# A spectral layer and a Walsh-Hadamard layer: storing the image between them in 128-partition transfers

**Profile.** The page is one execution under the profiler, slowest core; times in us unless marked ns, Lnnn a source line. Parts: engine busy times, 40 slices in busy tenths (PEclk is TensorE's granted clock), DMA queues, the critical chain, the costliest instruction groups (busy, mean ns, idle before and its releaser), DMA issues.

```text
span 1054.6 us, 18722 instructions; the slowest of 8 cores (1042.4 to 1054.6 us)
## 1 busy us (share of the span) xinstructions
PE 864.2 (82%) x7876; PEld 708.0 (67%) x7876; DVE 528.0 (50%) x712; ACT 651.8 (62%) x697; POOL 324.7 (31%) x210
## 2 busy tenths in 40 slices
PE   2788740466996887899999997897688799999996
PEld 0333310465663887799999996564688699999996
DVE  0211120133455455477777776545356377777774
ACT  0122110123765774899999984565675699999992
POOL 0000011100000000577777776000000377777773
PEclk9899975778999999899999999999899899999998
DMA  8999999956996997044444465997798044444444
GB/s 198 282 280 273 271 199 209 207 115 151 206 206 118 249 225 214 21 160 160 160 161 160 160 181 156 205 204 156 198 232 240 11 141 160 160 160 160 160 161 140
DMA packets 87810, 190.09 MB, mean 180 GB/s; under 512 B 11152, under 2 KB 14768, under 8 KB 85680
## 3 DMA queue, kind: packets, MB, share of 16 engines
q1 hardware_dynamic: 77376, 170.87, 59.8%
q0 software_dynamic: 4224, 16.78, 8.0%
q10 hardware_dynamic: 6128, 1.25, 0.7%
HBM read 120.44 MB, written 68.44 MB: 179 GB/s over the span
## 4 chain that ended last, share of the span: by engine, by line
PE 53%; DMA 13%; ACT 6%; DVE 4%; issue 1%; SPq 1%; ACTq 0%; DVEq 0%
PE psum L730 13%; PE psum L755 12%; PE psum L746 10%; DMA normed<-image 6%; PE psum L677 6%; PE psum L737 6%; ACT image L767 3%; PE psum L715 3%; PE psum L648 3%; DMA gathered<-x 3%; DMA sign<-x 1%; DMA soft<-x 1%; ACT image L815 1%; ACT along_w L831 1%; DMA xin<-x 1%
## 5 line engine op out<-in xcount | busy, mean ns | idle before, releaser
L867 POOL TENSOR_TENSOR soft<-soft,sign 128x1024 f32<-128x1024 f32 x64 | 137.5, 2149 | 517.0 <-ACT soft L835 517.0
L551 POOL TENSOR_TENSOR freq<-soft 128x512 f32<-128x512 f32 x128 | 160.4, 1275 | 5.0
L715 PE MATMUL psum<-mix,image 128*128 128x128 f32 x1024 | 128.3, 291 | 25.2 <-DVE image L944 20.1
L755 PE MATMUL psum<-wht_full,along_h 128*128 128x128 f32 x1024 | 136.2, 288 | 10.2 <-DVE along_h L991 10.1
L715 PEld LDWEIGHTS psum<-mix,image 128*128 128x128 f32 x1024 | 126.1, 207 | 27.2 <-DVE image L944 22.0
L730 PEld LDWEIGHTS psum<-wht_full,gathered 128*128 128x128 f32 x992 | 120.4, 198 | 24.5 <-issue 24.1
L755 PEld LDWEIGHTS psum<-wht_full,along_h 128*128 128x128 f32 x1024 | 129.0, 201 | 11.6 <-issue 11.6
L730 PE MATMUL psum<-wht_full,gathered 128*128 128x128 f32 x992 | 129.7, 286 | 0.9 <-ACT gathered L838 0.9
L838 ACT ACTIVATE gathered<-image 128x1024 f32<-128x1024 f32 x62 | 127.1, 2049 | 0.0
L746 PE MATMUL psum<-wht_full,freq 128*128 128x128 f32 x1024 | 125.8, 276 | 0.0
L746 PEld LDWEIGHTS psum<-wht_full,freq 128*128 128x128 f32 x1024 | 120.1, 193 | 0.5 <-issue 0.4
(11 more groups left out here) (75 smaller groups left out, 1120.4 us busy)
## 6 DMA issues: line engine op xcount, KB each, us to landing
image<-x SPq DMA_DIRECT2D x16, 2048.0 KB, 27.2
resid<-normed SPq DMA_DIRECT2D x63, 512.0 KB, 3.8
y<-resid SPq DMA_DIRECT2D x63, 512.0 KB, 3.0
normed<-image SPq DMA_DIRECT2D x24, 1024.0 KB, 10.0
xin<-x SPq DMA_DIRECT2D x80, 256.0 KB, 7.3
image<-w_re POOLq DMA_DIRECT2D x4, 2048.0 KB, 21.2
image<-w_im POOLq DMA_DIRECT2D x4, 2048.0 KB, 21.3
gathered<-x SPq DMA_DIRECT2D x16, 256.0 KB, 7.8
```

Source lines behind the costliest of these rows:

```text
L551: engine.tensor_tensor(freq[:, i % 2, s], part[:, :, 0], part[:, :, 1], op).then_inc(freq_made, 1)
L715: mm = pe.matmul(psum[:, bank + q // 4, P * (q % 4):P * (q % 4) + P], image[:, at:at + P], k["mix"][:, :], start=True, stop=True)
L755: mm = pe.matmul(psum[:, bank + o, W * r + P * s:W * r + P * s + P], along_h[:, s, o, r::2], k["wht_full"][:, :], start=True, stop=True)
L867: pool.tensor_tensor(part, part, sign[:, i % 2, :], ALU.mult).then_inc(soft_made, 1)
```

**Old kernel.**

- time, median of 2: 1059.99 us (1059.93 to 1060.05)
- the profiled execution: its time, its span: 1056.37 us, 1054.6 us
- TensorE (PE) busy: 864.2 us, 82%
- ScalarE (ACT) busy: 651.8 us, 62%
- VectorE (DVE) busy: 528.0 us, 50%
- HBM traffic: 120.44 MB read, 68.44 MB written
- stores of the normalised image: 48: 24 of 1024 KB, 8 of 512 KB, 16 of 256 KB
- reads of it in the layer stage: 64 of 512 KB
- issue of the first image's stores: 340.24 us, for 67.36 us

**Reference program.**

```python
x_ft = rfft2(x)                                    # 16 x 64 x 256 x 256, float32
top = einsum('bixy,ioxy->boxy', x_ft[:, :, :16, :16], w1)
bot = einsum('bixy,ioxy->boxy', x_ft[:, :, 240:, :16], w2)
h = gelu(irfft2(top and bot in place) + einsum('oi,bixy->boxy', conv_w, x) + conv_b + x)
x1 = group_norm(h, 32 groups) * gn_w + gn_b        # the normalised image
f = fwht(fwht(x1, axis=-1), axis=-2)
f = einsum('oc,bchw->bohw', Wq, f)                 # 64 x 64 over channels
f = sign(f) * maximum(abs(f) - T, 0)
y = ifwht(ifwht(f, axis=-1), axis=-2) + x1
```

**Change tried.** The internal tensor in HBM that holds the normalised image has the row half ahead of the channel now, so that its first two axes follow the 128 partitions of the SBUF image. A piece is stored by one transfer of 128 partitions in place of two of 64 (upper half first, then lower), with the same contiguous run per partition. A layer step's two channels are read back by two transfers of 64 partitions, one per row half, where one of 128 partitions did it. The semaphore counts follow: 16 in place of 32 per stored piece, 32 in place of 16 per step read. Bytes and the size of every contiguous run are unchanged.

```diff
@@ -425,8 +425,8 @@
 
     ahead, order, used = schedule()
     x_c = x.rearrange("b c (f r) w -> b c f (r w)", f=2)
-    normed_c = normed_dram.rearrange("b c (f r) w -> b f c (r w)", f=2)
-    normed_r = normed_dram.rearrange("b (s o) (p r) w -> b s p o (r w)", p=P, o=2)
+    normed_c = normed_dram.rearrange("b f c r w -> b (f c) (r w)")
+    normed_r = normed_dram.rearrange("b f (s o) (p r) w -> b s f p o (r w)", p=HALF, o=2)
     y_r = y_out.rearrange("b (s o) (p r) w -> b s p o (r w)", p=P, o=2)
     with ExitStack() as ctx:
         def sb(name, shape, dtype=FP32):
@@ -595,20 +595,20 @@
                     if s == 0:
                         sp.wait_ge(first_half_normed, b + 1)
                     part = slice(UNIT * SPILL_FROM[s], UNIT * last)
-                    for f in (1, 0):
-                        sp.dma_start(normed_c[b, f, :, part], image[C * f:C * f + C, part]).then_inc(spilled[s], 16)
+                    sp.dma_start(normed_c[b, :, part], image[:, part]).then_inc(spilled[s], 16)
                 if b + 1 < batch:
                     load_kept(sp, b + 1)
 
                 for s in range(SPILLS):
-                    sp.wait_ge(spilled[s], 32 * b + 32)
+                    sp.wait_ge(spilled[s], 16 * b + 16)
                 for s in range(STEPS + 1):
                     if s < STEPS:
                         if not is_last(b, s):
 
                             sp.wait_ge(y_stored[s % 2], 16 * (b * (STEPS // 2) + s // 2 + 1))
-                        sp.dma_start(layer_input(b, s).rearrange("p (o q) -> p o q", o=2),
-                                     normed_r[b, s]).then_inc(r_in[s % 2], 16)
+                        for f in range(2):
+                            sp.dma_start(layer_input(b, s)[HALF * f:HALF * f + HALF].rearrange("p (o q) -> p o q", o=2),
+                                         normed_r[b, s, f]).then_inc(r_in[s % 2], 16)
                     if s >= 1:
 
                         result = layer_input(b, s - 1).rearrange("p (o q) -> p o q", o=2)
@@ -809,7 +809,7 @@
                         act.wait_ge(*in_psum(b, "mix", i))
                         if i in SPILL_FROM:
 
-                            act.wait_ge(spilled[SPILL_FROM.index(i)], 32 * b + 32)
+                            act.wait_ge(spilled[SPILL_FROM.index(i)], 16 * b + 16)
                         got = slot_cols(slot).rearrange("p (r t m) -> p t r m", t=2, m=P)
                         put = image[:, UNIT * i:UNIT * i + UNIT].rearrange("p (r t m) -> p t r m", t=2, m=P)
                         act.activation(put[:, 0], got[:, 0], ACT.Copy).then_inc(half_copied, 1)
@@ -966,7 +966,7 @@
                     if step >= 3:
 
                         i, slot = step - 3, SLOT_OF["inv_w"]
-                        dve.wait_ge(r_in[i % 2], 16 * (b * (STEPS // 2) + i // 2 + 1))
+                        dve.wait_ge(r_in[i % 2], 32 * (b * (STEPS // 2) + i // 2 + 1))
                         begin = 0
                         if is_last(b, i):
                             begin = 2 * W
@@ -1001,7 +1001,7 @@
 
         spectrum = nc.dram_tensor("spectrum", [batch, C, NY, NP], FP32, kind="Internal").ap()
         mixed_modes = nc.dram_tensor("mixed_modes", [TILES, NX, 2, 3 * batch, YS * HALF_O], FP32, kind="Internal").ap()
-        normed = nc.dram_tensor("normed", [batch, C, H, W], FP32, kind="Internal").ap()
+        normed = nc.dram_tensor("normed", [batch, 2, C, HL, W], FP32, kind="Internal").ap()
         psum = ctx.enter_context(nc.psum_tensor("psum", [P, 8, 512], FP32))
         t = {
             "image": sb("image", [P, HL * W]),
```

**After the run.** New time over old: 0.9733, so faster.

The changed kernel takes 1031.57 us (median of 11 runs, 1028.7 to 1044.2) beside 1060.58 us for the kernel before; the ratio is 0.9733, interval 0.9709 to 0.9757, which is a gain of 2.7% or about 28 us. Some executions show a lower granted clock on the cores of one die and take longer; each ratio here compares undisturbed executions alone, while medians are over all. The profiled execution has a span of 1030.9 us where the one before had 1054.6 us. TensorE is still the bound.

The account below looks back on a forecast made before the run. With the store's wait nearly gone, TensorE was to set the mix; it was already busy throughout the layer loop. Up to 12 us off two mixes, counted as 9, read-back nothing: 1060 - 9 = 1051 us, range 1041 to 1062.

Parts of the forecast that it names:

- the 64-partition form is slow: Mix store: large 64-partition transfers were thought slow, 234 GB/s at DMA share 0.95; pooled into 128 partitions, about 270.
- small halves in quick alternation move more: Mix store before the change: where pieces are small and the two halves alternate quickly, 295 GB/s at share 0.88.
- the read-back in halves would hide: Layer loop: two 64-partition reads of 256 KB a step; even twice the 3.8 us latency should hide; counted as nothing.
- The strongest way to a slower kernel: Mix: wide store falls to the loads' 205 GB/s, 82 us instead of 67 per image, about 1088 us; slower by over 2%: 0.04.
- the case that HBM holds the rate: Mix store: if HBM, not the transfer form, limits it, nothing moves and the time stays at 1060 us; no separate chance.
- the start of the stage: First image's mix: 4.2 of TensorE's 10.0 us idle were said to stay, leaving some 6 us per image on the store.
- The 12 us counted for two images: Mix: up to 6 us of TensorE idle time per image removed once the store keeps up, 12 us in all.
- the ScalarE chain at the start: Mix: expected to keep some of the 12 us, so that 9 us were counted.
- The new rate: Mix store as one 128-partition transfer: 270 GB/s or so, with the wait nearly gone and TensorE setting the stage.
- a need of 260: Mix: at 2.0 us of TensorE per 512 KB unit, the store must move about 260 GB/s to stay out of the way.
- The chance of a gain over 2%: Whole kernel: faster by over 2% was given 0.04, within 2% 0.92.

**Why the prediction was wrong in size, and where it was right.**

**The main cause.** Each piece of the normalised image had been stored as two transfers, each confined to one half of the 128 partitions. Such a store moved about 246 GB/s of busy DMA time, too little to stay ahead of TensorE (its pace without pauses, 1.88 us for a unit of 512 KB, asks for about 278), so ScalarE waited to overwrite the image and TensorE ran dry. A store that reaches over all partitions moves about 420, ScalarE's wait for stores falls from 34.3 to 6.8 us over both images, and the mix stage falls from 74.0 to 60.3 us per image. With the layout and the read-back as changed, and the store put back into halves alone, the kernel was back at the time of before (ratio 1.0025, 0.9967 to 1.0083, TensorE idle 25.9 us in the mix). With the same two transfers of the same size, one on the odd and one on the even partitions, it took 1034.25 us beside 1065.93 (0.9687, 0.9618 to 0.9757, idle 6.3 us), and each transfer then wrote the same HBM addresses as one of the kernel before. So it is the span over the partitions, not the layout, the read-back, the addresses in HBM or the size of a transfer.

The Trainium skill, "SBUF — State Buffer", section "Door 1: The DMA port swizzle", says that partitions 0 to 63 reach only 8 of SBUF's 16 DMA ports and 64 to 127 the other 8, and gives 196 GB/s for 64 partitions against 328 for 128 at 1 MiB. The runs agree with it in direction, with 246 against about 420 GB/s of busy time, and so does the odd and even split at 419, which by that map reaches all 16 ports; no run here sees the ports themselves.

**Where it was right.** The forecast of 1051 us (1041 to 1062) named this mechanism: the 64-partition form is slow, ScalarE's wait for the store starves TensorE, and TensorE's own pace becomes the limit. Its sign that small halves in quick alternation move more, 295 GB/s at a share of 0.88, held in part: the old form in pieces of one unit moved 309 GB/s of busy time and gained 1.3%. It also held that the read-back in halves would hide, and it did: 3.9 us to land in place of 3.8, TensorE busy 99.99 of 100 us in a stretch of the layer stage, 235.6 us from the second image's first layer step to the end in both kernels. The strongest way to a slower kernel, that the wide store falls to 205 GB/s, did not come (its own terms give 1089 us for it, not the 1088 written), nor the case that HBM holds the rate: stores reached 442 GB/s in a window of 4 us on this core.

**What failed is the size: 9 us forecast, about 28 measured.** Three steps of the sum went wrong, and a rate beside it.

- Of TensorE's 10.0 us of waits in the first image's mix, 4.2 were called the start of the stage and kept. They were not. The timeline puts that 4.23 us pause at 357 to 361 us, 17 us into the stage and after 128 records, behind a store that had been in the chain of waits from 348.66 to 359.59 us; the start is a separate wait of 2.6 us for the normalising line. The table of waits gives the longest wait without its place, and nothing in it showed the place. All five pauses went, but for 0.2 us in the second image: 10 us per image in place of 6, or 8 us more over both.
- The busy time was taken as fixed, and the clock left out. After a long pause the granted clock fell, to 0.67 in the window 400 to 404 us, though TensorE was busy all through it. Its busy time in the mix fell from 128.3 to 120.3 us with the pauses: 8 us over both images that no count of idle time contains. Some 6.5 us of it are clock: four pauses of 2.8 to 4.2 us were each followed by 16.2 us for 128 records that take 14.56 us at full clock. What the last 1.5 us are was not separated. A sign was there before the change, in a mean of 291 ns for a matmul whose median was 275; of that excess 7 ns stay (mean 282 after, median 275), with the slow start of each mix.
- The 12 us counted for two images were cut to 9 because the ScalarE chain at the start was thought to keep some. The wait at the start is the same 2.6 us as before and was never in the 12, so nothing was to be taken off: 3 us.
- The new rate was put at about 270 GB/s, over a need of 260 that was worked out from the slowed matmuls. At the pace measured after, 60.3 us for 32 units, the need is about 278 GB/s, so 270 would not quite have kept up. The DMA engines move about 420 when busy, and no pause of over 0.23 us survives on this core.

Together: 9 us forecast, 8 for the pauses, 8 for the busy time and 3 wrongly taken off are 28 us. In the trace, 19.8 us less idle and 8.0 us less busy time in the mix are 27.8 us. The chance of a gain over 2%, put at 0.04, followed from the first two steps: 6 us of idle time per image are 1.1% and cannot give 2%, 14 us of idle and busy time can.

**What to carry to other kernels.**

Try a DMA that reaches over all 128 partitions, or, where it carries only 64 rows, over rows spread through the whole range: here that alone changed a store from 10.0 to 6.0 us for 1024 KB. Compare GB/s divided by DMA share between the stages of one profile: a stage well under the others with full engines, as the mix with 246, may have a transfer form that can be improved, and it pays only where something waits for the transfers. When a wait that starves TensorE goes away, take each pause and its place from the timeline, and look at the stretch behind it: the busy time above what the same number of records takes at full clock (16.2 against 14.56 us for 128 here) goes with the pause.

**What was not expected of the hardware.**

- The pauses of TensorE cost about a third as much again in clock: 19.8 us of idle time over two images came with 8.0 us more of busy time, some 6.5 of them clock. Pauses of 4.2 and 3.0 us were followed by windows at 0.71 and 0.67 of full clock, which is partly the 1.2 GHz level and partly 2.4. The two short pauses of about 0.3 us, at 350 and 388 us, and the one of 2.2 us at 378 us left it at 1.00. The length of the pause does not decide it alone: 2.81 us with the stores in halves again were followed by 64 records in 7.41 us, the full pace, and 2.68 us with pieces of one unit by 128 records in 16.19 us, the slowed one. Why was not found out. The Trainium skill describes, in "TensorE: Matmul & The Clock Gate", section "HAM oscillation", a TensorE that waits for DMA and then starts its next tile at the lower clock. This trace agrees for its long pauses, with 0.71 and 0.67 behind them.
- Two transfers of 64 partitions were as good as one of 128 when both spread over the range: 1034.25 us at a ratio of 0.9687 against 0.9733 for the single wide transfer. The Trainium skill's section "Can I just issue two DMAs to hit both halves?" in "SBUF — State Buffer" names one transfer over all 128 partitions as the only way to all 16 ports. For a transfer per half the run with halves agrees (ratio 1.0025); for a pair over odd and even partitions the measurement differs from it, and the measurement decides.
- All 8 cores run the same program, and one still reached 442 GB/s in a window of 4 us (364 to 368 us), while the other seven moved 201 to 393; its mean over the span is 184 GB/s. The bursts are short, so nothing is shown about how long such a rate could last.
